# Causal cross attention with scores from two-head row groups (K = 32) and two masked key copies

### What does this kernel compute?

```python
def _mha(q, k, v):                      # HEADS = 16, MASKED_BIAS = -10000.0
    B, Sq, D = q.shape                  # 8, 128, 256
    hd = D // HEADS                     # 16
    qh = q.reshape(B, Sq, HEADS, hd).transpose(0, 2, 1, 3)
    ...
    scores = jnp.einsum('bhqd,bhkd->bhqk', qh, kh) / math.sqrt(hd)
    causal = ki <= qi
    scores = jnp.where(causal[None, None], scores, MASKED_BIAS)
    attn = jax.nn.softmax(scores, axis=-1)
    out = jnp.einsum('bhqk,bhkd->bhqd', attn, vh)
    return out.transpose(0, 2, 1, 3).reshape(B, Sq, D)
x = x + _L1_xattn_ref(_layernorm(x, axis=-1), ctx_2048, ctx_2048)
```

### What does the change do?

A score product now takes 32 rows (two heads of 16) of queries and keys in place of 128, and writes 256 columns (those two heads) in place of 512. GpSimd writes two masked copies (even heads, odd heads) of both 128-row blocks in one instruction in place of eight copies in each of two instructions. A group of four heads is now two from the first block and two from the second, which `head_of` maps. Scores are issued for two groups at a time, in units 0 and 2: the two masks first, then the two groups' products in turn, on row groups next to each other.

```diff
-            keys = [[sb(f"keys{i}{kt}", [128, 8, S]) for kt in range(KT)] for i in range(2)]
+            ROWS = 2 * HD
+            keys = [sb(f"keys{i}", [128, KT, 2, S]) for i in range(2)]
...
+            def head_of(g, h):
+                return (h // 2) * (H // 2) + 2 * g + h % 2
...
-                            for kt in range(KT):
-                                pool.tensor_tensor(keys[c][kt][:, :, :], ctxT[:, kt, here].unsqueeze(1).to_broadcast([128, 8, S]),
-                                                   head_rows[:, :].unsqueeze(2).to_broadcast([128, 8, S]), ALU.mult).then_inc(keys_ready, 1)
...
+                            pool.tensor_tensor(keys[c][:, :, :, :], ctxT[:, :, here].unsqueeze(2).to_broadcast([128, KT, 2, S]),
+                                               parity[:, :].unsqueeze(1).unsqueeze(3).to_broadcast([128, KT, 2, S]), ALU.mult).then_inc(keys_ready, 1)
...
-                        def scores(g):
-                            kt, at = g // 2, (g % 2) * GH
-                            if g == 0:
+                        def scores(first):
+                            if first == 0:
                                 hold(pe, q_ready, p, 1, c, 0)
-                            hold(pe, keys_ready, p, KT, c, kt)
-                            hold(pe, shifted, p, GROUPS, c - 1, g)
-                            pe.matmul(SC[g][:, :], qT[c][:, kt, :], keys[c][kt][:, at:at + GH, :], start=True, stop=False)
-                            pe.matmul(SC[g][:, :], ident_h[:, :], mask_h[:, :].unsqueeze(1).to_broadcast([128, GH, S]),
-                                      start=False, stop=True).then_inc(scored, 1)
+                                hold(pe, keys_ready, p, 1, c, 0)
+                            for g in (first, first + 1):
+                                hold(pe, shifted, p, GROUPS, c - 1, g)
+                                pe.matmul(SC[g][:, :], ident_h[:, :], mask_h[:, :].unsqueeze(1).to_broadcast([128, GH, S]),
+                                          start=True, stop=False)
+                            for kt in range(KT):
+                                for g in (first, first + 1):
+                                    rows = slice(g * ROWS, (g + 1) * ROWS)
+                                    last = pe.matmul(SC[g][:, kt * 256:(kt + 1) * 256], qT[c][rows, kt, :], keys[c][rows, kt, :, :],
+                                                     start=False, stop=(kt == KT - 1))
+                                    if kt == KT - 1:
+                                        last.then_inc(scored, 1)
...
-                            if begin:
+                            if begin and unit % 2 == 0:
                                 scores(unit)
```

More of the change, by code:

```diff
@@ L1692, in causal_cross @@
             GROUPS = H // GH
-            head_rows = sb("head_rows", [128, 8])
+            ROWS = 2 * HD
+            parity = sb("parity", [128, 2])
             qT_all = sb("qT_all", [128, KT, N])
             qT = [sb(f"qT{i}", [128, KT, S]) for i in range(2)]
-            keys = [[sb(f"keys{i}{kt}", [128, 8, S]) for kt in range(KT)] for i in range(2)]
+            keys = [sb(f"keys{i}", [128, KT, 2, S]) for i in range(2)]
             values = [sb(f"values{i}", [128, H, HD + 1]) for i in range(2)]
@@ L1703, in causal_cross @@
             QT, SC, PT, OO = banks[4:8], banks[0:4], banks[4:6], banks[6:8]
-            rows_in = sem("x1_head_rows_in")
+            parity_in = sem("x1_parity_in")
             ones_set = sem("x1_ones_set")
@@ L1748, in _ @@
                 def _(sp):
-                    sp.dma_start(head_rows[:, :], a["head_rows"]).then_inc(rows_in, 16)
+                    sp.dma_start(parity[:, :], a["parity"]).then_inc(parity_in, 16)
                     sp.dma_start(kept["gate_int"][:, :, :], a["ffn1_gate"]).then_inc(ffn1_in, 16)
@@ L1765, in _ @@
                         pool.memset(values[i][:, :, HD:HD + 1], 1.0).then_inc(ones_set, 1)
-                    pool.wait_ge(rows_in, 16)
+                    pool.wait_ge(parity_in, 16)
                     def step(p, c, begin):
@@ L1771, in step @@
                             hold(pool, scored, p, GROUPS, c - 2, GROUPS - 1)
-                            for kt in range(KT):
-                                pool.tensor_tensor(keys[c][kt][:, :, :], ctxT[:, kt, here].unsqueeze(1).to_broadcast([128, 8, S]),
-                                                   head_rows[:, :].unsqueeze(2).to_broadcast([128, 8, S]), ALU.mult).then_inc(keys_ready, 1)
[L1775 to L1780, removed]
+                            pool.tensor_tensor(keys[c][:, :, :, :], ctxT[:, :, here].unsqueeze(2).to_broadcast([128, KT, 2, S]),
+                                               parity[:, :].unsqueeze(1).unsqueeze(3).to_broadcast([128, KT, 2, S]), ALU.mult).then_inc(keys_ready, 1)
+                            if is_first(p, c):
+                                norm.pool(pool, 4, 1)
+                            if isinstance(p, int) and p == 0:
+                                pool.wait_ge(q_evac, 1 if c == 0 else B // 2)
+                            pool.tensor_copy(qT[c][:, :, :], qT_all[:, :, here]).then_inc(q_ready, 1)
                             hold(pool, part_mixed, p, GROUPS, c - 2, GROUPS - 1)
@@ L1897, in mix @@
                             for h in range(GH):
-                                at = (g * GH + h) * (HD + 1)
+                                at = head_of(g, h) * (HD + 1)
                                 last = pe.matmul(OO[o % 2][:, at:at + HD + 1], probsT[g % 2][:, h * S:(h + 1) * S],
-                                                 values[o % 2][:, g * GH + h, :], start=True, stop=True)
+                                                 values[o % 2][:, head_of(g, h), :], start=True, stop=True)
                             last.then_inc(part_mixed, 1)
                         for unit in range(GROUPS):
-                            if begin:
+                            if begin and unit % 2 == 0:
                                 scores(unit)
@@ L2043, in tables @@
             "power": np.full((128, B), -0.5, f),
-            "head_rows": (np.arange(128)[:, None] // (D // H) == np.arange(8)[None, :]).astype(f)}
+            "parity": (np.arange(128)[:, None] // (D // H) % 2 == np.arange(2)[None, :]).astype(f)}
 def layout(i):
```

### What did one profiled run look like?

How to read it: one execution, slowest core, us unless ns; L and a number is a source line. 1 busy time by engine, 2 the same in 40 slices (tenths; PEclk the granted TensorE clock), 3 DMA queues, 4 the chain that set the end, 5 groups by cost and what they waited for, 6 DMA issues and landing times. The chain is left out here.

```text
span 984.5 us, 16549 instructions
## 1 busy us (share of the span) xinstructions
PE 871.1 (88%) x5356; PEld 726.5 (74%) x5358; DVE 714.9 (73%) x1205; ACT 565.5 (57%) x1356; POOL 507.3 (52%) x401
## 2 busy tenths in 40 slices
PE   2899999999987266899999999999999856998897
PEld 2788899888976145678888888888888744776674
DVE  5877787878757995788888888888888736667411
ACT  3666757675754254477777777777777533554310
POOL 2566656765751402376666666666666536453000
PEclk9999999999999597999999999999999967999899
DMA  6111011101000200101010101010100002000001
GB/s 235 44 44 43 0 43 43 43 0 43 12 1 1 74 1 1 54 2 54 1 53 0 53 0 53 0 53 0 53 0 12 1 1 94 1 0 1 1 1 43
DMA packets 9206, 28.44 MB, mean 29 GB/s; under 512 B 1585, under 2 KB 6257, under 8 KB 6865
## 3 DMA queue, kind: packets, MB, share of 16 engines
q1 hardware_dynamic: 9168, 27.98, 7.9%
HBM read 26.93 MB, written 1.05 MB: 28 GB/s over the span
## 5 line engine op out<-in xcount | busy, mean ns | idle before, releaser
L155 PE MATMUL bank<-xT_hi,a_w_hi 128*128 128x512 f32 x256 | 112.3, 439 | 3.4 <-DVE xT_lo L146 3.4
L155 PE MATMUL bank<-xT_lo,a_w_hi 128*128 128x512 f32 x256 | 102.4, 400 | 0.0
L155 PE MATMUL bank<-xT_hi,a_w_lo 128*128 128x512 f32 x256 | 102.2, 399 | 0.0
L1126 POOL TENSOR_TENSOR a_swapped<-a_swapped,rope 128x512 f32<-128x512 f32 x64 | 88.8, 1411 | 15.2 <-ACT a_swapped L1200 15.2
L155 PE MATMUL bank<-a_w_hi,xT_hi 128*128 128x256 f32 (+1 forms) x256 | 91.9, 359 | 1.8 <-DVE a_qT L1322 1.0
L352 POOL TENSOR_TENSOR a_swapped<-a_swapped,rope 128x512 f32<-128x512 f32 x32 | 49.4, 1543 | 74.3 <-ACT a_swapped L450 74.3
L155 PE MATMUL bank<-a_w_lo,xT_hi 128*128 128x256 f32 (+1 forms) x256 | 86.3, 337 | 0.0
L155 PE MATMUL bank<-a_w_hi,xT_lo 128*128 128x256 f32 (+1 forms) x256 | 86.3, 337 | 0.0
L1107 POOL TENSOR_TENSOR a_w_lo<-a_w_raw,a_w_hi 128x512 fp32r<-128x512 f32 (+1 forms) x30 | 48.0, 1601 | 30.7 <-ACT a_w_hi L1193 30.7
L116 POOL TENSOR_TENSOR ln_rstd<-ln_var_eps,ln_power 128x4 f32<-128x4 f32 x12 | 12.2, 1023 | 96.1 <-DVE ln_var_eps L110 85.6
L155 PEld LDWEIGHTS bank<-xT_hi,a_w_hi 128*128 128x128 f32 x256 | 49.2, 192 | 15.0 <-DVE a_qT L1322 4.7
(11 more groups left out here) (232 smaller groups left out, 2825.2 us busy)
## 6 DMA issues: line engine op xcount, KB each, us to landing
a_w_raw<-in_w SPq DMA_DIRECT2D x8, 1280.0 KB, 5.5
a_w_raw<-in_w SPq DMA_DIRECT2D x8, 1024.0 KB, 4.8
x_ffn_w<-in_ffn_w SPq DMA_DIRECT2D x2, 1024.0 KB, 11.3
x<-in_x SPq DMA_DIRECT2D x1, 1024.0 KB, 5.7
ctx<-in_ctx SPq DMA_DIRECT2D x1, 1024.0 KB, 10.4
out<-x SPq DMA_DIRECT2D x1, 1024.0 KB, 4.5
f_gate_int<-in_ffn_gate SPq DMA_DIRECT2D x1, 704.0 KB, 4.4
f_up_int<-in_ffn_up SPq DMA_DIRECT2D x1, 704.0 KB, 5.8
```

Source lines behind the costliest of these rows:

```text
L155: last = pe.matmul(out, w, x, start=(kts[0] == 0 and i == 0), stop=(kts[-1] == KT - 1 and i == len(passes) - 1))
L1126: pool.tensor_tensor(sw, sw, rope1[:, 1:2, :].to_broadcast([128, HB, S]), ALU.mult).then_inc(sine_done, 1)
```

### How long did it take before?

| what | value |
|---|---|
| median of 3 runs | 987.02 us |
| the profiled execution, span | 984.5 us |
| TensorE (PE) busy | 871.1 us (88%) |
| VectorE (DVE) busy | 714.9 us (73%) |
| ScalarE (ACT) busy | 565.5 us (57%) |
| GpSimd (POOL) busy | 507.3 us (52%) |
| score products, L1881 | 827.5 to about 902 us of the span |

### What happened to the run time?

Slower: a run takes 4.1% more time than it did.

The changed kernel takes 1028.66 us (median of four, 1025.63 to 1029.70) against 988.50 us (median of four, 985.74 to 990.14): a ratio of 1.0406, 95% interval 1.0377 to 1.0436. It is 40 us slower, where 979 us was forecast. The profiled execution has a span of 1026.8 us against 984.5 us.

A forecast was written before the change was run, and what follows sets the result against it. TensorE was taken to bound the stage. Per pair, 1.07 us of overlapped passes plus 0.22 and 0.1 us gave about 1.39 against 1.88 us, 8 us less over 16 pairs, with perhaps half a microsecond at the start: 979 us, range 973 to 989.

The forecast's parts named there:

- "TensorE is the limit": In this stage TensorE was taken as the bound, busy for all 65 us of the window at full granted clock.
- other engines follow: In this stage VectorE, at 69% of the old unit, was to follow a stage about 10% shorter.
- Row groups run side by side, five slots of 0.213 us, 1.07 us for eight passes: Score products: passes of different row groups overlap, started in order, so a pair's passes take 1.07 us against 1.88 before.
- 0.32 us for each pair for changing product size and for loading weights: Cost added to each pair's scores: 0.22 us for switching between 128-row and smaller products, 0.1 us for twice the weight loads.
- the two terms: For each pair's scores, 1.07 us for eight overlapping passes, and the 0.22 plus 0.1 us added for size changes and weight loads.
- the slot that did not exist: The fifth of the five slots forecast for a pair's eight score passes, 0.213 us each.
- 8 us were forecast: Score products: 0.49 us less for each pair of groups, 8 us less over 16 pairs.
- Half a microsecond at the start from fewer key copies: Start of the stage: halving GpSimd's key writes was to save perhaps half a microsecond there and nothing else on TensorE's path.
- "a granted clock of 1.00": Whole stage: TensorE's old durations, such as 0.107 us for 128 columns, were used as measured at this clock.
- The named way to the other side, row groups that don't overlap: Score passes in series: 0.15 us more for each pair, so about 989.5 us; chance about a quarter.

### Why was the prediction wrong?

**Main cause.** The kernel is 40 us slower because TensorE ran the whole stage at 1.2 GHz in place of 2.4 GHz: granted clock 0.50 over 110 us without an idle moment, where it was 1.00 before. A pair of head groups (two masks, eight score passes, then transposes and value products) took 7.88 us in place of 4.82 us. The stage comes in at the low clock in both kernels: in the changed one TensorE waits 3.42 us for the layer norm ahead of it, and the granted clock is 1.00 from 818 to 823 us and 0.56 in the next four. In the kernel before, the clock rose within the first four microseconds of the stage, in which TensorE ran K = 128 score products and masks; with K = 32 products in place of the former it did not. With one useless K = 128 product added to each pair the clock was 1.00 and the time 988.31 us (one execution), 40 us less for more work.

**"TensorE is the limit", and other engines follow.** Right, and more than was meant: TensorE was busy without a break. Busy time says nothing of the rate.

**Row groups run side by side, five slots of 0.213 us, 1.07 us for eight passes.** They do run side by side, but the number came out by luck. Where the changed stream had the full clock, the eight passes took 1.06 us, against 1.72 us with K = 128 in the same order. But they start two at a time, in four slots and not five: 0.31, 0.22, 0.22 and 0.31 us. Four plain slots would be 0.86 us; the other 0.2 us stands in the first and the last slot, next to the change of product size.

**0.32 us for each pair for changing product size and for loading weights.** About right in size: with the full clock a pair took 4.17 us, where the K = 128 kernel in the same order took 4.68 us, or 3.82 us with 0.86 us in place of its 1.72 us of passes. The difference is 0.35 us, 0.2 us of it inside the 1.06 us. So the two terms together were 0.16 us too high, about the slot that did not exist, and a pair gains 0.65 us at the full clock, about 10 us over sixteen, where 8 us were forecast. With extra K = 128 products in the first two sequences only, the kernel took 980.88 us beside 990.92 us of the kernel before, one execution each. That this too is 10 us is chance: its stage took 75.9 us in place of 79.0, as the four extra products and a tail at the low clock take back most of the gain, and the rest lies outside of the stage or is the scatter of single executions (985.34 to 991.00 us for the kernel before).

**Half a microsecond at the start from fewer key copies.** Too little: from the first transposes of the stage to its first mask or score product passed 10.9 us before (816.59 to 827.53) and 7.7 us in the changed kernel (818.72 to 826.41); with the eight copies put back into the new order it was 12.7 us. Against 40 us it does not matter.

**The step that failed: the durations of the kernel before were carried over at "a granted clock of 1.00".** The sum took 0.107 us for 128 columns, and the parts that the change does not touch, as fixed. They hang on the clock: four transposes took 0.90 us in place of 0.43, four value products 1.57 us in place of 0.82. And the change took away the products that had stood where the clock rose. Busy time by window shows it, first two windows of the kernel before, which were there to be read, then two of the changed one (window, length, busy time of TensorE, its weight loads, VectorE, ScalarE and GpSimd with counts, then the granted clock, DMA share, GB/s):

```profile
827.00:831.00 4.00, 3.47 (x5) 1.48 (x6) 1.17 (x3) 3.00 (x3) 3.46 (x4) 0.50 0.00 0
831.00:835.00 4.00, 4.00 (x20) 2.26 (x18) 3.57 (x6) 2.12 (x4) 2.64 (x2) 0.96 0.00 0
```

```profile
827.00:831.00 4.00, 4.00 (x16) 1.88 (x16) 1.48 (x3) 1.96 (x3) 3.31 (x2) 0.50 0.03 9
831.00:835.00 4.00, 4.00 (x20) 3.03 (x17) 3.66 (x6) 2.68 (x5) 1.38 (x2) 0.50 0.02 4
```

Asking which products stood before the rise would have shown that they were the ones being replaced.

**The named way to the other side, row groups that don't overlap.** It did not happen, and its price of 989.5 us has nothing to do with the measured time. The clock was not among the ways that were named.

**What the runs settle about the clock, and what not.** The order is not the cause: with the new order and K = 128 the clock rose to 1.00. The overlap is not needed: with K = 32 products forced one behind the other it stayed at 0.50 (1056.94 us). And it is not that the K = 32 stream can't run at the full clock: after four extra K = 128 products it held 1.00 to the end of its steady part, and over ten executions of such a kernel the times leave little room for a loss before an induced stall. A wait of 1.57 us in that stream was followed by the loss of the clock, and it did not come back in the rest of the stage. With a burst of K = 128 products ahead of the stage the clock was lost in the first pairs, where TensorE waited 0.56 and 0.66 us for probabilities; and in the tail of the stage, where no scores are left, it was lost 4 us behind a wait of 0.64 us with no idle moment between. How long a wait the stream bears was not measured, and whether in the tail the wait did it at all is not shown. Why the same stream keeps 2.4 GHz but does not regain it from 1.2 GHz stays open; no run here shows what the chip counts. The Trainium skill, page "TensorE: Matmul & The Clock Gate", section "Part 1: The HAM clock gate", says that "the default state is throttled, and activity releases the throttle." The runs agree that it does not come up by itself: in this stage the clock rose in each of the kernels with K = 128 score products or extra ones, and in 110 us of K = 32 scores, transposes and 17-column products without an idle moment it did not.

### What carries over to other kernels?

When a change makes TensorE's products smaller (fewer rows, same columns), look first at where the granted clock rises in the stage, and whether the products that raise it are among those that the change takes away; if they are, price the whole stage at both levels. A stage may stay at the low clock though TensorE never idles, so the clock has to be read beside the busy share. A few full products among the first ones can be worth far more than they cost, if the stream behind them is steady: here four of them turned 1028.66 us into 980.88 us (one execution).

### What did the runs show of the hardware that was not expected?

- The granted clock of one and the same stream, without waits, was 0.50 or 1.00 for as long as it ran, by how it began: 110 us at 0.50, or 40 us and more at 1.00.
- One wait of 1.57 us of TensorE, in a stream of K = 32 scores, transposes and 17-column products, was followed by the low clock for the remaining 25 us of the stage.
- Float32 passes of 32 rows on two row groups started two at a time, 0.22 us apart for 256 columns at 2.4 GHz, though the program issues the product of one group before that of the other.
- Changing between 128-row and 32-row products and back, with twice as many weight loads, cost about 0.35 us for each pair of groups at 2.4 GHz.
